# Block-local attention in steps of 128 queries with one interleaved TensorE order

### Which function is being tuned?

```python
# HEADS = 16, DIM_HEAD = 64, HEIGHT = 16, KERNEL = 5, pad = 2
qkv = xp @ w_qkv
q, k, v = jnp.split(qkv, 3, axis=-1)
out_bos = v[:, :1]
...
k_bos, k = (k[:, :, 0], k[:, :, 1:])
v_bos, v = (v[:, :, 0], v[:, :, 1:])
q = q[:, :, 1:]
...
idx = jnp.arange(X)[:, None] + jnp.arange(K)[None, :] * dil
kw = kp[:, :, idx].reshape(b, h, X, kernel_numel, d)
vw = vp[:, :, idx].reshape(b, h, X, kernel_numel, d)
...
sim = jnp.einsum('bhnid,bhnjd->bhnij', qw, kw)
sim = jnp.where(mask[None, None], mask_value, sim)
attn = stable_softmax(sim, axis=-1)
attn = jnp.einsum('gh,bhnij->bgnij', w_th, attn)
out = jnp.einsum('bhnij,bhnjd->bhnid', attn, vw)
...
return (out @ w_out + b_out)[:, :n]

# in the network
x = x + _L0_attn_ref(_layernorm(x, axis=-1), L0_attn_w_qkv, L0_attn_w_out, L0_attn_b_out, L0_attn_w_th)
```

### What does the change do?

A step is now one group of 128 queries. `w_qT` and `w_yT` have two buffers. TensorE runs one order in which, between the blocks of group g, stand the scores of g + 1 (in two halves), the queries of g + 2, the transposed keys of g + 1, and behind them the projection of g - 1. Query and projection matmuls have 128 columns in place of 256, and there are twice as many. The first queries and scores stand in front of the mixing, and the first softmax, normalisation and mixing are interleaved on VectorE. Three of the four last transposes stand in front of the last projection. The diff, cut:

```diff
@@ -397,10 +397,13 @@
 ROW = 16
 QB = 2 * ROW
 KEYS = 2 * QB + 1
-SUB = 256
+SUB = 128
 SB = SUB // QB
 STEPS = SEQ // SUB
-GB = 4
+GB = SB
+GROUPS_N = BATCH * STEPS
+Q_USES = WH * SUB // CHUNK
+CHUNKS_V = WH * WD // P
 HG = WH * QB // P
...
-        uses = [("ln", k) for k in range(CHUNKS)] + [("g", j) for j in range(4)]
-        for s in range(BATCH * STEPS):
-            if s >= 2:
-                uses.append(("out", s - 2))
-            uses += [("keys", s, j) for j in range(SB // 4)] + [("q", s, j) for j in range(WH // 2)]
-        uses += [("out", BATCH * STEPS - 2), ("out", BATCH * STEPS - 1), ("first", 0)]
+        uses = [("g", 0), ("g", 1), ("ln", 0), ("g", 2), ("g", 3)] + [("q", 0, j) for j in range(Q_USES)]
+        uses += [("ln", 1), ("ln", 2), ("keys", 0), ("ln", 3)] + [("q", 1, j) for j in range(Q_USES)]
+        for g in range(GROUPS_N):
+            if g + 2 < GROUPS_N:
+                uses += [("q", g + 2, j) for j in range(Q_USES - 1)]
+            if g + 1 < GROUPS_N:
+                uses.append(("keys", g + 1))
+            if g + 2 < GROUPS_N:
+                uses.append(("q", g + 2, Q_USES - 1))
+            if g:
+                uses.append(("out", g - 1))
+            if g == 1:
+                uses.append(("first", 0))
+        uses.append(("out", GROUPS_N - 1))
         self.misc = {u: n for n, u in enumerate(uses)}
+        self.made = {u: n + 1 for n, u in enumerate(u for u in uses if u[0] != "ln")}
...
-        both = K.scratch(WH * SUB)
-        K.w_qT = both.rearrange("p (b h q) -> p b h q", b=SB, h=WH)
-        K.w_mix = both.rearrange("p (r h o) -> p r h o", r=2, h=WH)
+        K.w_qT = K.scratch(2 * WH * SUB).rearrange("p (r b h q) -> p r b h q", r=2, b=SB, h=WH)
         K.w_prob = K.scratch(2 * GB * HG * KEYS).rearrange("p (r b h k) -> p r b h k", r=2, b=GB, h=HG)
         K.w_probT = (K.scratch(HG * P), K.xnT[:, :])
-        K.w_yT = K.scratch(WH * SUB).rearrange("p (h n) -> p h n", h=WH)
+        both = K.scratch(2 * WH * SUB)
+        K.w_yT = both.rearrange("p (r h n) -> p r h n", r=2, h=WH)
+        K.w_mix = both.rearrange("p (r h o) -> p r h o", r=2, h=WH)
...
+        def mix(c):
+
+            if c == 0:
+                pe.wait_ge(S.masked, 1)
+            pe.wait_ge(S.mix_ready, c + 1)
+            for n in range(WH * D // CHUNK):
+                nc.tensor.matmul(K.bank[1 + n], K.w.w_vT[:, c, :], K.w_mix[:, c % 2, 4 * n:4 * n + 4, :],
+                                 start=(c == 0), stop=(c == CHUNKS_V - 1))
+            i = nc.tensor.matmul(K.bank[5][:, 0:D], K.w.w_vT[:, c, :], K.w.w_out[:, c, :],
+                                 start=(c == 0), stop=(c == CHUNKS_V - 1))
+            i.then_inc(S.mix_used, 1)
+
+        def scores(g, blocks):
+
+            if blocks[0] == 0:
+                if g:
+                    pe.wait_ge(S.masked, g)
+                pe.wait_ge(S.keys_ready, g + 1)
+                pe.wait_ge(S.misc_used, self.misc["q", g, Q_USES - 1] + 1)
+            for b in blocks:
                 for h in range(HG):
-                    i = nc.tensor.matmul(K.bank[1 + b][:, h * KEYS:(h + 1) * KEYS],
-                                         K.w_qT[:, bl, 4 * h:4 * h + 4, :],
-                                         K.w_keys[:, s % 2, bl, :], start=True, stop=True)
-            i.then_inc(S.scores_done, 1)
-
-        def probs_T(n):
+                    i = nc.tensor.matmul(K.bank[1 + b][:, h * KEYS:(h + 1) * KEYS], K.w_qT[:, g % 2, b, 4 * h:4 * h + 4, :],
+                                         K.w_keys[:, g % 2, b, :], start=True, stop=True)
+            if blocks[-1] == GB - 1:
+                i.then_inc(S.scores_done, 1)
+
...
+        def queries(g, j):
+
+            batch, at = g // STEPS, LEAD + 1 + SUB * (g % STEPS)
+            bank = self.misc_bank(pe, ("q", g, j))
+            if j == 0:
+                pe.wait_ge(S.misc_used, self.misc["ln", self.last_chunk(g)] + 1)
+            if g == 0:
+                pe.wait_ge(S.misc_used, self.misc["g", 2 * (j // 2) + 1] + 1)
+            for n in range(4):
+                i = nc.tensor.matmul(bank[:, n * SUB:(n + 1) * SUB], K.w_g[:, 4 * j + n, :], K.w_xT[:, batch, at:at + SUB],
+                                     start=True, stop=True)
+            i.then_inc(S.misc_done, 1)
+
+        def project(g):
+
+            pe.wait_ge(S.y_ready, GB * (g + 1))
+            bank = self.misc_bank(pe, ("out", g))
             for h in range(WH):
-                i = nc.tensor.matmul(bank[:, 0:SUB], K.w_m[:, h, :], K.w_yT[:, h, :], start=(h == 0), stop=(h == WH - 1))
+                i = nc.tensor.matmul(bank[:, 0:SUB], K.w_m[:, h, :], K.w_yT[:, g % 2, h, :], start=(h == 0), stop=(h == WH - 1))
             i.then_inc(S.misc_done, 1)
 
...
-        pe.wait_ge(S.m_ready, 1)
-        pe.wait_ge(S.misc_used, CHUNKS + 4)
-        keys_T(0)
-        for j in range(WH // 2):
-            queries(0, j)
-        for s in range(BATCH * STEPS):
-
-            pe.wait_ge(S.misc_used, self.misc[("q", s, WH // 2 - 1)] + 1)
-            scores(2 * s)
-            if s:
-                attend(2 * s - 1)
-                project(s - 1)
-            scores(2 * s + 1)
-            attend(2 * s, s + 1 if s + 1 < BATCH * STEPS else None)
-        attend(2 * BATCH * STEPS - 1)
-        project(BATCH * STEPS - 1)
...
+        product(0)
+        product(1)
+        normed(0)
+        product(2)
+        product(3)
+        pe.wait_ge(S.zeroed, 1)
+        for j in range(Q_USES):
+            queries(0, j)
+        scores(0, range(GB))
+        normed(1)
+        mix(0)
+        normed(2)
+        mix(1)
+        keys_T(0)
+        mix(2)
+        normed(3)
+        mix(3)
+        queries(1, 0)
+        mix(4)
+        queries(1, 1)
+        for c in range(5, CHUNKS_V):
+            mix(c)
+        queries(1, 2)
+        queries(1, 3)
+        pe.wait_ge(S.m_ready, 2)
+        for g in range(GROUPS_N):
+            near, far = g + 1 < GROUPS_N, g + 2 < GROUPS_N
+            probs_T(g, 0)
+            if near:
+                scores(g + 1, range(0, 2))
+            probs_T(g, 1)
+            mean_key(g, 0)
+            if near:
+                scores(g + 1, range(2, 4))
+            if far:
+                queries(g + 2, 0)
+            probs_T(g, 2)
+            mean_key(g, 1)
+            if far:
+                queries(g + 2, 1)
+            probs_T(g, 3)
+            mean_key(g, 2)
+            if far:
+                queries(g + 2, 2)
+            if near:
+                keys_T(g + 1)
+            mean_key(g, 3)
+            if far:
+                queries(g + 2, 3)
+            if g:
+                project(g - 1)
+            if g == 1:
+                bank = self.misc_bank(pe, ("first", 0))
+                pe.wait_ge(S.misc_used, self.misc["ln", 3] + 1)
+                for b in range(BATCH):
+                    i = nc.tensor.matmul(bank[:, b:b + 1], K.w_m[:, WH, :], K.w_xT[:, b, LEAD:LEAD + 1], start=True, stop=True)
+                i.then_inc(S.misc_done, 1)
+        pe.wait_ge(S.misc_used, self.misc["out", GROUPS_N - 3] + 1)
+        for k in range(CHUNKS - 1):
+            final(k)
+        project(GROUPS_N - 1)
+        pe.wait_ge(S.misc_used, len(self.misc))
+        final(CHUNKS - 1)
...
+        product(0)
+        product(1)
+        normed(0)
+        product(2)
+        product(3)
         act.wait_ge(S.zeroed, 1)
+        gather_keys(0)
+        for j in range(Q_USES):
+            queries(0, j)
+        normed(1)
+        gather_keys(1)
+        normed(2)
         keys_T(0)
-        for j in range(WH // 2):
-            queries(0, j)
-        for s in range(BATCH * STEPS):
-            if s:
-                for b in range(GB):
-                    probs_T(GB * (2 * s - 1) + b)
-            exp(2 * s)
-            if s:
-                project(s - 1)
-            for b in range(GB):
-                probs_T(GB * 2 * s + b)
-                if s + 1 < BATCH * STEPS:
-                    if b == 0:
-                        keys_T(s + 1)
-                    for j in range(2 * b, 2 * b + 2):
-                        queries(s + 1, j)
-                if b == 1:
-                    exp(2 * s + 1)
-        for b in range(GB):
-            probs_T(GB * (2 * BATCH * STEPS - 1) + b)
-        project(BATCH * STEPS - 1)
-        u = ("first", 0)
-        evacuate(u, K.w_outT[:, :, 0:1], bank(u)[:, 0:BATCH].unsqueeze(2), count=done(u), bias=K.w.w_bias)
+        normed(3)
+        queries(1, 0)
+        queries(1, 1)
+        exp(0)
+        act.wait_ge(S.mix_used, CHUNKS_V)
+        nc.scalar.activation(K.w_m[:, WH, :], K.bank[5][:, 0:D], ACT.Copy).then_inc(S.m_ready, 1)
+        nc.scalar.activation(K.w_m[:, 0:WH, :].rearrange("p (n h) d -> p n (h d)", n=4),
+                             K.psum[:, CHUNK:5 * CHUNK].rearrange("p (n x) -> p n x", n=4), ACT.Copy).then_inc(S.m_ready, 1)
+        queries(1, 2)
+        queries(1, 3)
+        for g in range(GROUPS_N):
```

(238 more changed lines are left out.)

### What does the profiler show before the change?

The page is one execution under the profiler, slowest core; times in us unless marked ns, Lnnn a source line. Parts: engine busy times, 40 slices in busy tenths (PEclk is TensorE's granted clock), DMA queues, the critical chain, the costliest instruction groups (busy, mean ns, idle before and its releaser), DMA issues. The chain is left out here.

```text
span 2497.0 us, 29404 instructions
## 1 busy us (share of the span) xinstructions
PE 1977.6 (79%) x9919; PEld 1175.0 (47%) x9919; DVE 1267.4 (51%) x2877; ACT 974.2 (39%) x1798; POOL 176.6 (7%) x232
## 2 busy tenths in 40 slices
PE   7999788988889998885488445868555759899977
PEld 4667566656557765452254333646333412122224
DVE  2222433343422223554455676757686568687823
ACT  3444132322224443333233111645312328687872
POOL 0000000000000000000000000000000202222221
PEclk9999888788779998995698677979777869899997
DMA  5000000000000000000000000000000032311000
GB/s 231 0 0 0 0 0 1 0 1 1 1 1 1 0 0 0 0 0 0 0 0 0 1 0 0 1 1 0 0 0 1 26 89 56 74 34 34 2 1 17
DMA packets 13062, 35.78 MB, mean 14 GB/s; under 512 B 2160, under 2 KB 9648, under 8 KB 10672
## 3 DMA queue, kind: packets, MB, share of 16 engines
q1 hardware_dynamic: 12976, 34.68, 4.6%
HBM read 23.99 MB, written 4.39 MB: 11 GB/s over the span
## 5 line engine op out<-in xcount | busy, mean ns | idle before, releaser
L2243 DVE TENSOR_REDUCE scratch<-psum 128x1 f32<-128x1024 f32 x256 | 300.5, 1219 | 82.9 <-PE psum L2066 82.9
L2203 ACT ACTIVATE scratch<-psum 128x512 f32<-128x512 f32 x512 | 273.0, 599 | 65.6 <-PE psum L2094 64.7
L288 ACT ACTIVATE scratch<-psum,w_moe 128x512 f32<-128x512 f32 x256 | 174.7, 687 | 222.1 <-PE psum L236 220.5
L246 PEld LDWEIGHTS psum<-w_moe,scratch 128*128 128x128 f32 x2048 | 236.9, 192 | 23.1 <-issue 23.0
L236 PE MATMUL psum<-normed_T,w_moe 128*128 128x512 f32 x512 | 238.1, 607 | 0.0
L246 PE MATMUL psum<-w_moe,scratch 128*128 128x128 f32 x2048 | 237.7, 274 | 0.0
L366 DVE SCALAR_TENSOR_TENSOR residual<-psum,scratch,residual 128x128 f32 x256 | 72.1, 344 | 310.9 <-PE psum L246 310.8
L158 PE MATMUL psum<-w_const,normed 128*128 128x128 f32 x168 | 37.1, 361 | 181.2 <-DVE normed L1162 99.0
L2094 PE MATMUL psum<-w_moe,scratch 75*128 75x512 bf16 x512 | 164.0, 392 | 12.9 <-DMA w_moe<-dense_max 9.1
L236 PEld LDWEIGHTS psum<-normed_T,w_moe 128*128 128x128 f32 x512 | 93.3, 193 | 105.8 <-issue 98.3
L2107 PE MATMUL psum<-scratch 128*32 128x512 f32 x1024 | 139.0, 615 | 0.7 <-ACT scratch L2203 0.7
(11 more groups left out here) (311 smaller groups left out, 3379.7 us busy)
## 6 DMA issues: line engine op xcount, KB each, us to landing
dense_parts<-scratch SPq DMA_DIRECT2D x8, 384.0 KB, 3.4
w_moe<-dense_parts SPq DMA_DIRECT2D x16, 192.0 KB
scratch<-dense_parts SPq DMA_DIRECT2D x16, 192.0 KB
w_window<-in_window SPq DMA_DIRECT2D x1, 2372.5 KB, 18.6
w_routed<-in_routed SPq DMA_DIRECT2D x1, 2248.0 KB, 23.5
w_moe<-in_moe SPq DMA_DIRECT2D x1, 2133.0 KB, 9.0
w_sinks<-in_sinks SPq DMA_DIRECT2D x1, 2116.5 KB, 28.6
w_moe<-in_moe SPq DMA_DIRECT2D x1, 2048.0 KB, 13.4
```

The costliest lines, as they stand in the source:

```text
L246: i = nc.tensor.matmul(K.bank[5 + e % 2][:, t * P:(t + 1) * P], K.moe_hidden[:, e % 2, h, t * P:(t + 1) * P], K.w.moe_w2[:, e, h, :], star ...
L288: nc.scalar.activation(K.moe_hidden[:, e % 2, h, :], K.bank[2 + u % 3][:, :], ACT.Gelu, bias=K.w.moe_b1[:, u:u + 1]).then_inc(S.hidden_rea ...
L2203: nc.scalar.activation(K.e_prob[:, g % 2, h, :], K.bank[4 + (QUAD * g + h) % 3], ACT.Exp, scale=E_D ** -0.5)\
L2243: nc.vector.tensor_reduce(K.e_max[:, w % 2, column:column + 1], K.psum[:, 2 * (at % 2) * CHUNK:2 * (at % 2 + 1) * CHUNK], AXX, ALU.max, ne ...
```

### How fast was the old version?

| | |
|---|---|
| time, median of 3 | 2483.05 us (2482.69 to 2495.01) |
| profiled execution | 2498.78 us, span 2497.0 us |
| PE busy | 1977.6 us (79%) |
| PE weight load busy | 1175.0 us (47%) |
| DVE busy | 1267.4 us (51%) |
| ACT busy | 974.2 us (39%) |
| granted TensorE clock, mean | 0.858 |

### Faster or slower?

The kernel now needs 4.8% less time.

The changed kernel took 2369.97 us (median of 4, 2367.68 to 2372.38) against 2489.03 us for the kernel before beside it: ratio 0.9515, 95% interval 0.9469 to 0.9561, so 119 us faster (109 to 132 us by that interval). The forecast was a gain of 87 us counted from 2483.05 us; the gain measured was 119 us.

The account below looks back on a forecast made before the run. The prediction took TensorE to bound the attention stage. Savings of 69 us in the loop and 20 us at the head, less 2 us for the last groups, made 87 us, so 2396 us, range 2370 to 2430.

Parts of the forecast that it names:

- TensorE bounds the stage, at a clock of 0.81, and the thin stretches cause the low clock.: Attention stage: TensorE busy 278 of 322 us; low clock comes where a second group is attended alone, and mostly goes.
- Every wait of the loop is covered in the new order.: Loop: scores or queries cover each wait for a ScalarE or VectorE copy, removing 44 us of waits.
- the way to end slower: Loop: each group waits 3 us, clock stays at half; groups of 26 us, 2511 us; slower at all given 0.02.
- Halving the columns of queries and projection costs nothing.: Queries and projection: no cost, as a 128-column matmul took 0.114 us and a 256-column one 0.236 us.
- A group needs about 18 us at the full clock, and 18.5 to 19 us in fact.: Loop: a group of 128 queries falls from 23 us to 18.5 to 19 us, saving about 16 x 4.3 = 69 us.
- The last groups give back about 2 us.: End of the loop: the last groups have less to interleave and lose a few us, entered as 2 us.
- The head gives about 20 us.: Before the loop: first scores and softmax under mixing, second group's scores into the loop, TensorE starting earlier save about 20 us.

### Why the time fell by 119 us, and where the prediction was short

The main cause is the interleaved order of TensorE's work in the loop. With only the interleaving taken out (all scores of the next group first, then transposes and mean keys with nothing in between, then queries and projection, ScalarE's order following), and steps of 128, both double buffers and the new head kept, the kernel took 2491.1 us in place of 2370.0 us, and 0.9989 (0.9969 to 1.001) of the kernel before. Its loop took 382 us in place of 264 us, and that is 16 us more than in the kernel before, which interleaved every first group; the shorter head made up for that. Call this the thin order. The interleaved one pays twice:

- It covers waits. In the loop before, TensorE was not busy for 51 us, 24 us of them where a mean key waited for VectorE to copy the one before it. After, it was 6 us. In the thin order it was 57 us.
- It keeps TensorE's clock up. The same 1900 matmuls of the loop kept TensorE busy for 325 us at a mean granted clock of 0.83 in the thin order and for 258 us at 0.98 in the interleaved one. Of these 66 us an estimated 11 us belong to the waits too: there are 70 more of them, and in front of each the last 0.16 us of a row, which the next piece covers in a dense stream, lie open. That leaves about 55 us for the clock beside some 63 us for the waits, so the two are of about one size. It was the gaps that held the clock down: the kernel before, given 32 additional matmuls (27.5 us of work) in its gaps, went from 0.82 to 0.93 and became 28 us faster; the thin order with 48 us of additional matmuls became 16 us faster.

The Trainium skill, "TensorE: Matmul & The Clock Gate", section "A second HAM failure mode: psum-queue depth-cycling", describes a kernel in which TensorE idles briefly but so often between groups of matmuls that its clock goes back and forth between its two levels. The traces here agree: in the thin order the longest wait was 1.5 us, and in one group TensorE was busy for 6.6 of the 10 us of transposes and mean keys, and the dense 5 us of queries behind them ran at a mean of 0.57.

The steps of the prediction:

- *TensorE bounds the stage, at a clock of 0.81, and the thin stretches cause the low clock.* Right: with additional matmuls in the bare groups of the kernel before, the clock of its loop rose from 0.82 to 0.93.
- *Every wait of the loop is covered in the new order.* Nearly: TensorE was not busy for 5.7 us in 264, of which 1.5 us in the middle 214 us. So the way to end slower, groups that wait 3 us each on VectorE and ScalarE, did not come about.
- *Halving the columns of queries and projection costs nothing.* Nearly right: at the full clock the queries of a group cost 3.61 us in 128 columns and 3.46 us in 256 (half of four pieces of 1.73 us from start to start). Two projections of 128 queries cost 3.57 us each, and one of 256 queries lasted 7.17 us. That last row is from the kernel before with additional matmuls in its gaps, as the unfilled one ran it at the low clock (9.39 us):

```profile
636.97 7.17 PE L554 MATMUL psum<-scratch 128*128 128x256 f32 x32 [0.78 <-DVE scratch L734]
```

- *A group needs about 18 us at the full clock, and 18.5 to 19 us in fact.* This is the step that failed. A group took 16.3 us. The sum added the durations of rows, but in a dense stream the next piece starts before the row ahead has ended: transposes of 0.60 us cost 0.44, mean keys of 1.02 us cost 0.86, scores of 3.7 us cost 3.5, queries and projection of 3.8 us each cost 3.6. The terms as stated add up to 18.4 us, so over a group that is 2.1 us. The rest, 0.1 to 0.6 us, was a loss by the clock that I had left in and that did not come: the middle of the loop ran at 0.98. So the loop saved 101.5 us, 6.3 us a group, where 69 us were forecast, 4.3 us a group.
- *The last groups give back about 2 us.* About right: sixteen groups of 16.3 us are 261 us, and the loop took 263.9 us. The last two groups have no queries to interleave, and the last 19 us of the loop ran at 0.91.
- *The head gives about 20 us.* It gave 17.4 us, and each of the reasons named had a part. With the first queries, scores and softmax put back behind the mixing (and with them the queries of the second group, and all four normalisations in front of it), the kernel took 2380.3 us. Its loop started 5.6 us later than in the changed kernel, behind a wait of 4.06 us for the first softmax, and then lost 5.7 us by a low clock, 11.4 us together. The other 11.8 us of the head were there with that old order too: the mixing ended 4.0 us earlier, as TensorE builds `w_g` while VectorE still normalises, and behind it the scores of one group stand in front of the loop instead of two, the first of them behind the queries of 128 and not of 256. Moving the scores forward also cost something: a wait of 4.45 us inside the mixing, with a product of 6.78 us in place of 3.60 us behind it.

Not measured apart: what each interleaved piece (scores, queries, projection) does alone, and the double buffers without the small steps. Steps of 128 and double buffers with the order of the kernel before were not run either, so it is open whether they bring something of their own, and whether the order could do without them. What is shown is that with them and without the interleaving the gain is gone.

### What carries over to other kernels?

Where TensorE bounds a stage, short waits can cost more than their own length, as they did here: read the granted clock beside the busy share in windows of a few us, and count with a gap the work behind it that ran at the low clock. A cheap test can come before any restructuring: fill the gaps with matmuls whose results nobody uses. Here that made the kernel 28 us faster, and the order that puts useful work there gained 119 us together with the new head. For the cost of a piece in a dense stream, take start to start, not the duration of the row.

### What did the runs show of the hardware that I had not expected?

- More work made a kernel faster: 32 additional matmuls of 128x512, ratio 0.9886 (0.9869 to 0.9903), with the mean granted clock of the loop up from 0.82 to 0.93.
- In the thin order, with no wait over 1.5 us, TensorE was busy for 6.6 of 10 us, and the granted clock of the dense 5 us behind them was a mean of 0.57, so at 1.2 GHz for much of them.
- A wait of 4.06 us in front of the loop was followed by 14 us at a mean of 0.53, though TensorE was busy all the time; the 225 us behind them ran at 1.00. Behind a wait of 4.45 us inside the mixing of the changed kernel, the clock was back after 7 us:

```profile
312.00:319.20 7.20, 6.76 (x10) 2.88 (x11) 2.59 (x2) 0.00 (x0) 0.00 (x0) 0.54 0.00 0
319.20:325.00 5.80, 5.68 (x29) 3.58 (x27) 0.00 (x0) 1.87 (x2) 0.00 (x0) 1.00 0.00 0
```

Why the one took twice as long as the other, no run here shows.
